# Second attention: turned query and key stacks by transposing DMA into three buffers

## The diff under test

The stacks are widened from 96 to 128 columns in memory, the rest filled with ones. Three transposing DMAs for each step, issued by SyncE, read them from memory and write K and both halves of Q turned, into three buffers. The turns on TensorE, the copies on ScalarE and the plain loads are left out, and the three banks of the maxima are theirs alone, in turn.

```diff
+WIDE2 = 8
...
-        stk = [sb(f"p_stk{i}", [P, HEADS2, PARTS, DH2], BF16) for i in range(4)]
+        stk = [sb(f"p_stk{i}", [P, HEADS2, WIDE2, DH2], BF16) for i in range(4)]
...
             pool.memset(V2, 1.0).then_inc(s["ones_set"], 1)
+            for i in range(4):
+
+                pool.memset(stk[i][:, :, PARTS:, :], 1.0).then_inc(s["ones_set"], 1)
...
-STACK_SLOTS = (0, 3, 8, 12, 16)
...
+STACKS_HELD = 3
...
-        stk = [sb(f"b_stk{i}", [P, ST_N, GROUP + 1, STACK], BF16) for i in range(2)]
...
-        Q = [sb(f"b_Q{i}", [STACK + 2, 2, GROUP, BANK], BF16) for i in range(2)]
-        K = [sb(f"b_K{i}", [STACK + 2, S], BF16) for i in range(2)]
+        Q = [sb(f"b_Q{i}", [P, 2, GROUP, BANK], BF16) for i in range(STACKS_HELD)]
+        K = [sb(f"b_K{i}", [P, S], BF16) for i in range(STACKS_HELD)]
...
         @block.sync
         def _(sp):
-            def load(n, p):
-                b, g = n // KV2, n % KV2
-                src = stack_dram.rearrange("(b t) p (h w) -> b p t h w", b=B, w=STACK)[bass.ds(b, 1)].rearrange("b p t h w -> (b p) t h w")
-                for t in range(ST_N):
-                    sp.dma_start(stk[p][:, t, 0:GROUP, :], src[:, t, bass.ds(g * GROUP, GROUP), :]).then_inc(loaded[p], 16)
-                sp.dma_start(stk[p][:, :, GROUP:, :].rearrange("p t h w -> p t (h w)"), src[:, :, bass.ds(g + H2, 1), :].rearrange("p t h w -> p t (h w)")).then_inc(loaded[p], 16)
-
-            load(0, 0)
-
-            def minus_rows(n, p, c):
+            def load(n):
+
+                b, g, i = n // KV2, n % KV2, n % STACKS_HELD
+                tokens = stack_dram.rearrange("(b t) p w -> b (t p) w", b=B)[b]
+                wide = WIDE2 * DH2
+                sp.dma_start_transpose(K[i][:, :].rearrange("p (a s) -> p a s", a=1),
+                                       tokens[:, (H2 + g) * wide:(H2 + g + 1) * wide]).then_inc(loaded[i], 16)
+                for c in range(2):
+                    sp.dma_start_transpose(Q[i][:, c, :, :], tokens[c * BANK:(c + 1) * BANK, g * GROUP * wide:(g + 1) * GROUP * wide]).then_inc(
+                        loaded[i], 16)
+
+            load(0)
+
+            def minus_rows(n, c):
 
                 sp.wait_ge(s["turn_copied"], n * 4 + 2 * c + 3)
                 for m, part in enumerate((hi[c], lo[c])):
-                    sp.dma_start(Q[p][STACK + m:STACK + m + 1, c, :, :].rearrange("p h s -> p (h s)"), part[:, :]).then_inc(minus_in[c], 16)
+                    sp.dma_start(Q[n % STACKS_HELD][STACK + m:STACK + m + 1, c, :, :].rearrange("p h s -> p (h s)"), part[:, :]).then_inc(minus_in[c], 16)
 
             def step(n1, n2, n3, p):
                 if n2 is not None:
-                    minus_rows(n2, 1 - p, 1)
+                    minus_rows(n2, 1)
                 if n1 is not None:
 
-                    sp.wait_ge(s["stack_ready"], n1 * (GROUP + 1) + 1)
                     b, g = n1 // KV2, n1 % KV2
                     if n3 is not None:
                         sp.wait_ge(s["pv_done"], n3 * NU2 + NU2 + RING2)
                     sp.dma_start(V[p][:, :, :], V2[:, bass.ds(b, 1), bass.ds(g, 1), :, :].rearrange(
                         "p b g t w -> p (b g t) w")).then_inc(s["v_in"], 16)
 
-                    load((n1 + 1) % STEPS2, 1 - p)
-                    minus_rows(n1, p, 0)
+                    if n1 + 1 < STEPS2:
+                        if n3 is not None:
+
+                            sp.wait_ge(s["scores_ready"], (n3 + 1) * NU2)
+                        load(n1 + 1)
+                    minus_rows(n1, 0)
 
             run(sp, step)
-            sp.wait_ge(loaded[0], 144 * (STEPS2 // 2 + 1))
...
-                    if n1 is not None and k in STACK_SLOTS:
-                        n = STACK_SLOTS.index(k)
-                        bank = SHARED_BANK["stack", n]
-                        act.wait_ge(s["stack_ready"], n1 * (GROUP + 1) + n + 1)
-                        if n == 0:
-                            act.activation(K[p][0:STACK, :], TR[bank], ACT.Copy).then_inc(bank_used[bank], 1)
-                        else:
-                            act.activation(Q[p][0:STACK, :, n - 1, :], TR[bank].rearrange("p (c s) -> p c s", c=2),
-                                           ACT.Copy).then_inc(bank_used[bank], 1)
...
-            for i in range(2):
-                dve.memset(K[i][STACK:, :], 1.0).then_inc(s["dve_consts"], 1)
...
-                bank = SHARED_BANK[x]
+                bank = u % MAX_BANKS
...
-                pe.matmul(SC[k % SCORE_BANKS][:, a:], K[p2][:, j * P:(j + 1) * P], Q[p2][:, c, h, a:],
+                pe.matmul(SC[k % SCORE_BANKS][:, a:], K[q][0:STACK + 2, j * P:(j + 1) * P], Q[q][0:STACK + 2, c, h, a:],
...
-            def stack(n1, n2, p, n):
-                bank_free(n1, n2, ("stack", n))
-                for t in range(ST_N):
-                    last = pe.transpose(TR[SHARED_BANK["stack", n]][:, t * P:(t + 1) * P], stk[p][:, t, (n - 1) % (GROUP + 1), :], identb[:, :])
-                last.then_inc(s["stack_ready"], 1)
-
-            def maximum(n, p, u, n1, n2, x):
+            def maximum(n, u):
                 h, i, ch = MAX2[u]
+                q = n % STACKS_HELD
                 w = min(BANK, (i + 1) * P - ch * BANK)
-                if x[0] == "max" and (i, ch) == MAXU[0]:
-
-                    for y in (("stack", 0), ("stack", h + 1)):
-                        pe.wait_ge(bank_used[SHARED_BANK[y]], used_so_far(n1, n2, y) + 1)
-                bank_free(n1, n2, x)
-                last = pe.matmul(MX[SHARED_BANK[x]][:, 0:w], Q[p][0:STACK, i // 4, h, i % 4 * P:(i % 4 + 1) * P],
-                                 K[p][0:STACK, ch * BANK:ch * BANK + w], start=True, stop=True)
-                last.then_inc(s["max_ready"], 1)
+                if u == 0:
+                    pe.wait_ge(loaded[q], 48 * (n // STACKS_HELD + 1))
+                pe.wait_ge(s["max_used"], n * NU2 + u + 1)
+                pe.matmul(MX[u % MAX_BANKS][:, 0:w], Q[q][0:STACK, i // 4, h, i % 4 * P:(i % 4 + 1) * P],
+                          K[q][0:STACK, ch * BANK:ch * BANK + w], start=True, stop=True).then_inc(s["max_ready"], 1)
 
...
-                    if n1 is not None and k in STACK_SLOTS:
-                        n = STACK_SLOTS.index(k)
-                        if n == 0:
-                            pe.wait_ge(loaded[p], (n1 - p) * 72 + 144)
-                        stack(n1, n2, p, n)
...
-    stack_dram = nc.dram_tensor("stack_rows", [NT, P, HEADS2 * STACK], BF16, kind="Internal").ap()
+    stack_dram = nc.dram_tensor("stack_rows", [NT, P, HEADS2 * WIDE2 * DH2], BF16, kind="Internal").ap()
```

More of the change, by code:

```diff
@@ L953, in _ @@
             dve.wait_ge(s["w_in"], 64)
-            dve.wait_ge(s["ones_set"], 1)
+            dve.wait_ge(s["ones_set"], 5)
             for i in range(4):
@@ L1019, in _ @@
             act.wait_ge(s["w_in"], 64)
-            act.wait_ge(s["ones_set"], 1)
+            act.wait_ge(s["ones_set"], 5)
             act.sem_inc(s["v_copied"], 4)
@@ L1094, in step @@
                     turn(r + 1, 1 - p)
-            pe.wait_ge(s["ones_set"], 1)
+            pe.wait_ge(s["ones_set"], 5)
             turn(0, 0)
@@ L1168, in attention_two @@
         ident = sb("b_ident", [P, P])
-        identb = sb("b_identb", [P, P], BF16)
         causal = sb("b_causal", [P, BANK])
@@ L1176, in attention_two @@
         SM = ps("b_SM", [P, BANK])
-        TR = [m[0:STACK, :].bitcast(BF16) for m in MX]
-        names = ("consts", "dve_consts", "stack_ready", "max_ready", "minus_ready",
+        names = ("consts", "dve_consts", "max_ready", "max_used", "minus_ready",
                  "turn_ready", "turn_copied", "scores_ready", "exp_done", "masked", "pv_done",
@@ L1181, in attention_two @@
         s = {k: sem(f"b_{k}") for k in names}
-        loaded = [sem(f"b_loaded{i}") for i in range(2)]
+        loaded = [sem(f"b_loaded{i}") for i in range(STACKS_HELD)]
         minus_in = [sem(f"b_minus_in{c}") for c in range(2)]
-        bank_used = [sem(f"b_bank_used{i}") for i in range(MAX_BANKS)]
         block = ctx.enter_context(nc.Block())
@@ L1198, in _ @@
         def _(pool):
-            for m in (ident, identb, causal):
+            for m in (ident, causal):
                 pool.memset(m[:, :], 0.0).then_inc(s["consts"], 1)
[L1201 to L1204, removed]
+            pool.wait_ge(s["consts"], 2)
+            pool.affine_select(out=ident[:, :], in_=ident[:, :], compare_op=ALU.not_equal, fill=1.0, base=0,
+                               pattern=[[-1, P]], channel_multiplier=1).then_inc(s["consts"], 1)
             pool.affine_select(out=causal[:, BANK - P:], in_=causal[:, BANK - P:], compare_op=ALU.is_ge, fill=NEG, base=0,
@@ L1295, in _ @@
             dve.memset(peak[:, :, :, :], 3 * NEG).then_inc(s["dve_consts"], 1)
-            for i in range(2):
-                dve.memset(K[i][STACK:, :], 1.0).then_inc(s["dve_consts"], 1)
[L1298 to L1301, removed]
+            dve.wait_ge(s["dve_consts"], 1)
```

(38 more changed lines are left out.)

## The program it belongs to

```python
q = qkv[..., :NH * HD].reshape(B, S, NH, HD)
k = qkv[..., NH * HD:(NH + NKV) * HD].reshape(B, S, NKV, HD)
v = qkv[..., (NH + NKV) * HD:].reshape(B, S, NKV, HD)
q = _apply_rope(q, cos, sin)
k = _apply_rope(k, cos, sin)
k = jnp.repeat(k, groups, axis=2)
v = jnp.repeat(v, groups, axis=2)
scale = HD ** (-0.5)
scores = jnp.einsum('bqhd,bkhd->bhqk', q, k) * scale
causal = jnp.tril(jnp.ones((S, S), dtype=bool))
scores = jnp.where(causal[None, None], scores, jnp.finfo(scores.dtype).min)
probs = jax.nn.softmax(scores, axis=-1)
attn = jnp.einsum('bhqk,bkhd->bqhd', probs, v).reshape(B, S, NH * HD)
```

## Baseline

| | |
|---|---|
| time, median of 3 | 2652.44 us (2651.32 to 2653.33) |
| span of the profiled execution | 2649.7 us |
| TensorE (PE) busy, of the span | 2298.3 us, 87% |
| VectorE (DVE) busy | 1721.0 us, 65% |
| ScalarE (ACT) busy | 1482.3 us, 56% |
| GpSimd (POOL) busy | 1042.7 us, 39% |
| DMA, mean over the span | 50 GB/s |

### One profiled run, no edit

The page is one execution under the profiler, slowest core; times in us unless marked ns, Lnnn a source line. Parts: engine busy times, 40 slices in busy tenths (PEclk is TensorE's granted clock), DMA queues, the critical chain, the costliest instruction groups (busy, mean ns, idle before and its releaser), DMA issues. The chain is left out here.

```text
span 2649.7 us, 45024 instructions
## 1 busy us (share of the span) xinstructions
PE 2298.3 (87%) x13112; PEld 1473.3 (56%) x13112; DVE 1721.0 (65%) x4524; ACT 1482.3 (56%) x3260; POOL 1042.7 (39%) x1792
## 2 busy tenths in 40 slices
PE   4899999999999999999837599999999757999990
PEld 3666666666666667666424233333333555888880
DVE  6777774777557773777258677777777275444445
ACT  3666664666556664666338477777777543333332
POOL 0255442555345543455407222222222104555554
PEclk8999999999999999999869699999999877999995
DMA  2011110011101010111124311111111432111115
GB/s 91 17 29 26 30 24 20 20 30 30 25 20 30 26 29 15 25 25 29 27 72 164 106 36 36 36 35 36 30 25 36 156 122 76 51 53 51 53 47 194
DMA packets 140876, 131.20 MB, mean 50 GB/s; under 512 B 74272, under 2 KB 110880, under 8 KB 139488
## 3 DMA queue, kind: packets, MB, share of 16 engines
q1 hardware_dynamic: 131552, 109.64, 13.9%
q0 software_dynamic: 9088, 18.70, 2.4%
HBM read 87.44 MB, written 33.75 MB: 46 GB/s over the span
## 5 line engine op out<-in xcount | busy, mean ns | idle before, releaser
L1275 ACT ACTIVATE b_P<-b_SC 128x512 f32<-128x512 f32 (+3 forms) x768 | 328.6, 497 | 162.7 <-PE b_SC L1378 161.4
L294 POOL TENSOR_TENSOR a_A<-a_A,a_P 128x512 f32<-128x512 f32 (+3 forms) x320 | 307.3, 960 | 280.4 <-PE a_O L633 261.0
L463 ACT ACTIVATE a_P<-a_SC 128x512 f32<-128x512 f32 (+3 forms) x640 | 292.2, 469 | 173.6 <-PE a_SC L616 166.7
L521 DVE CUSTOM_DVE_ANT_0 a_MX<-a_MX,a_causal 128x128 f32<-128x128 f32 (+3 forms) x512 | 248.3, 501 | 150.2 <-PE a_MX L689 144.7
L1217 POOL TENSOR_SCALAR_AFFINE_SELECT b_P<-b_P 128x128 f32<-128x128 f32 x512 | 147.5, 294 | 442.7 <-ACT b_P L1275 432.1
L333 POOL TENSOR_SCALAR_AFFINE_SELECT a_P<-a_P 128x128 f32<-128x128 f32 x448 | 170.3, 386 | 338.5 <-ACT a_P L463 334.4
L615 PE MATMUL a_SC<-a_QR,a_KR 128*128 128x512 f32 (+3 forms) x768 | 296.9, 390 | 5.2 <-DMA a_QS<-a_minusT 3.2
L1325 DVE CUSTOM_DVE_ANT_0 b_MX<-b_MX,b_causal 128x128 f32<-128x128 f32 (+3 forms) x512 | 248.7, 498 | 80.4 <-PE b_MX L1427 77.9
L689 PE MATMUL a_MX<-a_KR,a_QR 128*128 128x512 f32 (+3 forms) x768 | 270.4, 361 | 27.9 <-DVE a_peak L521 24.2
L1427 PE MATMUL b_MX<-b_K,b_Q 96*128 96x512 bf16 (+3 forms) x768 | 251.3, 339 | 42.5 <-ACT b_Q L1286 14.2
L616 PE MATMUL a_SC<-a_QS,a_KS 65*128 65x512 f32 (+3 forms) x768 | 266.0, 350 | 0.0
(11 more groups left out here) (277 smaller groups left out, 4602.6 us busy)
## 6 DMA issues: line engine op xcount, KB each, us to landing
a_inv<-inv_rows SPq DMA_DIRECT2D x128, 128.0 KB, 3.0
stack_rows<-p_stk SPq DMA_DIRECT2D x32, 480.0 KB, 2.7
a_W<-in_w_pair SPq DMA_DIRECT2D x34, 384.0 KB, 3.7
b_stk<-stack_rows SPq DMA_DIRECT2D x136, 96.0 KB, 2.2
W<-in_w SPq DMA_DIRECT2D x8, 1024.0 KB, 7.5
c_E<-done_rows SPq DMA_DIRECT2D x8, 1024.0 KB, 6.8
n_x<-in_x SPq DMA_DIRECT2D x4, 1024.0 KB, 10.1
a_fold<-a_total SPq DMA_DIRECT2D x256, 1.0 KB, 1.8
```

Of the source, the lines that this page charges most:

```text
L294: eng.tensor_tensor(acc[h][c][:, a:], acc[h][c][:, a:], buffer(n, h)[:, a:], ALU.add).then_inc(added[h], 1)
L463: act.activation(buffer(n, h)[:, a:], SC[h][:, a:], ACT.Exp, scale=DH1 ** -0.5).then_inc(s["exp_done"], 1)
L521: dve.tensor_tensor_reduce(MX[c % MAX_BANKS1][:, 0:w], MX[c % MAX_BANKS1][:, 0:w], causal[:, BANK - w:], 1.0, 3 * NEG, ALU.add, ALU.max, p ...
L1275: act.activation(probs[k % RING2][:, a:], SC[k % SCORE_BANKS][:, a:], ACT.Exp, scale=DH2 ** -0.5).then_inc(s["exp_done"], 1)
```

## Timing with the edit

New time over old: 0.9678, so faster.

The kernel went from 2652.08 us (2651.32 to 2653.33, median of 4 runs) to 2566.22 us (2561.18 to 2571.10, 4 runs): a ratio of 0.9678, 95% interval 0.9667 to 0.9690, or 86 us less. In the two profiled executions the span fell from 2649.7 to 2566.6 us, by 83.1 us.

The account below looks back on a forecast made before the run. The prediction put TensorE first in the second attention, with VectorE the floor close below. From 2652 us it took 59 us for turns and waits over 16 steps and added 4 us for the first load: 2597 us, range 2560 to 2660 us.

Parts of the forecast that it names:

- The maxima also get their three banks to themselves; I count nothing for it.: In the second attention, the row maxima no longer share their PSUM banks; counted as no gain.
- The turns were counted at their busy time: Second attention, TensorE: removing 40 turns a step, at 9.3 us for 120, saves 3.1 us a step.
- 0.6 us of waits: Second attention: of the maxima's 6.0 us of waits for ScalarE's copies over three steps, 0.6 us a step counted as saved.
- the 3.7 us a step that were summed: Second attention: 3.1 us of turns and 0.6 us of waits saved a step, 59 us over 16 steps.
- the floor close below TensorE: Second attention: VectorE, busy 444 us against TensorE's 526, limits a step to 26.1 us at least.
- forecast at 30.8 us: Second attention: the step's length after the saving of 3.7 us, still above VectorE's 26.1 us.
- 34.5 us (586 us over 17): Second attention before the change: 16 overlapped heads' steps and a tail, taken as 17 steps of about 34.5 us.
- The transposing loads were estimated at 13 us a step: Each attention step loads 1.3 MB turned in 13 us, hidden since issued some 28 us before it is wanted.
- The nine plain loads: The attention step's old loads, read as up to 96 KB each; a 96 KB row of 2.2 us helped price the new.
- The feared way to the other side: Transposing loads take 36 us a step, pace steps at about 39 us, kernel near 2725 us; slower given 0.26.
- The start was forecast 4 us later: Start of the second attention: only the first transposing load is not hidden, adding 4 us.
- the stores were to cost nothing: The stores of the stacks grow from 480 to 640 KB, hidden behind four buffers, adding nothing.

## Review

### Why the prediction held, and where it missed

The prediction was 2597 us, and 2566 us were measured: right in direction and within the range, but with a gain of 55 us forecast where 86 us came.

- The main cause of the outcome: 40 turns on TensorE and five ScalarE copies a step are gone, and the row maxima have all three of their PSUM banks again. With all the work put back but no bank shared the kernel took 2616.0 us, 50 us more than the changed one's 2566.2; with the old order of work as a whole, banks shared, it took 2653.1 us, and 2655.8 us when only the maxima's wait for the copies was left out: 87 to 90 us more, all of the gain. So, counted in this order, 50 us are the work, and some 37 to 40 us the sharing of the banks by a plan that leaves the maxima two of three for the first 14 of a step's 48. That each copy there also waits for its turns is worth at most the 11 us that this wait and the maxima's wait for the copies cost together without a shared bank (2626.8 us).
- The traces point to the plan's fixed order, and not to copies that came late: with the banks shared and the explicit wait left out, a maximum waited for a copy once in the whole run, for 1.5 us. In 300 us from the middle the maxima waited 63.9 us for VectorE to free a bank, and VectorE 60.9 us for maxima; with the same work and no bank shared it was 29.8 us and 47.6 us. A plan that shares the banks but sets one aside for less long was not run.
- The step that failed is "The maxima also get their three banks to themselves; I count nothing for it." It was worth 37 to 40 us, as much as either kind of work alone. The rows read before the change pointed elsewhere: they named 6.0 us in three steps as the maxima's wait for the copies. With that wait taken away and the banks still shared the step stayed at 35.30 us; with the wait kept (and each copy behind its turns) and no bank shared the kernel took 2626.8 us, only 11 us more than with both left out.
- The turns were counted at their busy time, 3.1 us a step. Put back alone they cost 1.9 us a step, 35 us in all, since part of them falls into TensorE's waits. That term was too large.
- ScalarE's copies were taken to lie off the path but for 0.6 us of waits. Put back alone, with nobody waiting for them, they cost 1.8 us a step, 37 us in all, though ScalarE was busy for only 79% of the window. The two terms overlap, at 2.8 us a step together. So the 3.7 us a step that were summed were neither the right terms nor the right sum; it was 5.13 us.
- VectorE was named as the floor close below TensorE, at 26.1 us a step. In the steady steps its busy time was 27.9 us before and 27.0 us after, so the floor was nearer than forecast. The step, forecast at 30.8 us, came out at 30.17, with VectorE busy for 269 of 300 us and TensorE for 290; the floor was not reached, and no run shows which of the two would stop a further gain. That the length came so near although the saving was too small is chance: the step before had been taken as 34.5 us (586 us over 17), where fourteen steady steps took 35.3 us each and the other three 30.6 us.
- The transposing loads were estimated at 13 us a step from plain loads and called hidden. They took 9.1 us at the one place where they are waited for, and the kernel with the whole old order of work and these loads took 2653.1 us, as before. The nine plain loads were read as up to 96 KB each; eight are, and the ninth is 192 KB, which the sum did not use. The feared way to the other side, a transfer so slow that it paces the steps, did not come.
- The start was forecast 4 us later because of the first load, and the stores were to cost nothing. The attention's first load was indeed issued 4.1 us later, but for the stores: from the projection's first store to that load it took 78.9 us before and 82.0 to 83.8 us in all seven kernels with widened stacks. In the changed one ScalarE waited 4.8 us for the stores, against 1.0 us before. The first load itself took only 1.7 us longer than the plain ones, and no turn or copy followed it. So the number was right by luck, and the reason was wrong.
- Some 5 us of the measured gain belong to no step. They fell in routing and experts, which the change does not touch and which took 570.4 to 577.5 us over all eight traces.

### What to carry to other kernels

When a producer and its consumer pass work through a ring of three buffers, count what else is put in these buffers. A visitor for which one of them is set aside makes a ring of two out of it, and the profile then shows only small waits on both sides (at most 1.6 us each here) and an engine (VectorE here) that is busy for 79% where it reached 90% after the change. The wait that a row names is not what its removal is worth: here the named wait was worth nothing while the banks were shared. An engine at 70 to 80% also isn't off the path when its long instructions stand between short ones that another engine waits for, so price a 1 us copy by what queues behind it, not by its engine's share.

### What the runs showed of the hardware

A transposing load of 1024 rows of 256 B kept SyncE's queue for 1.3 us and landed in 3.9 us (medians of the changed kernel), one of 512 rows of 1 KB kept it for 1.7 to 3.4 us and landed in 5.0 us. Together the first ones were as fast as plain loads (143 against 132 GB/s), and in steps of the same length they raised the DMA's busy share from 0.14 to 0.23 (the kernel before against its order of work with the new loads) for 1.33 times the stack's bytes. A step's length was also strikingly exact: the kernel before, the old order of work with the new loads, and the one without the maxima's wait all took 35.30 us a step, though they differ in how stacks are loaded and in what the maxima wait for. What they share is the plan of the banks and the work.
